# Transposes of embeddings, edges and feed-forward rows moved from TensorE to 32x32 block loads and VectorE, with the split on GpSimd

## The chip, the cores and the metric

The kernel runs on one core of one Trainium2 chip. The metric is the device time of one execution in microseconds, as a median of runs; lower is better. Engines are called as in the profile: PE is TensorE (PEld its weight loads), DVE VectorE, ACT ScalarE, POOL GpSimd, SP SyncE, which here issues all DMAs.

## The reference, cut to what matters

```python
h = jnp.maximum(_layernorm(x, axis=-1), 0.0)          # x: (32, 256, 512)
pe = h                                                # the embeddings
eq, nk, nv = (_lin(pe, w, b) for the n2e weights)     # _lin: x @ w.T + b, 512 -> 512
edge = _attn(eq, nk, nv, adj transposed)              # 8 heads of 64, masked softmax
edge = _ln(edge + pe, norm1_g, norm1_b)
nq = _lin(pe, e2n_q); ek, ev = _lin(edge, e2n_k), _lin(edge, e2n_v)
node = _ln(pe + _attn(nq, ek, ev, adj), norm2_g, norm2_b)
hid = gelu(_lin(node, ffn_w1, ffn_b1))                # 512 -> 2048
out = x + _ln(node + _lin(hid, ffn_w2, ffn_b2), norm3_g, norm3_b)
```

## The kernel before

All matrix products are done in fp32r with every operand split into a high and a low part, so that a product is three matmuls (`three`: hi·hi, hi·lo, lo·hi). The high part is made by ACT or DVE with a cast, the low part by a subtraction.

**Attention stage** (`attention_part`). The 32 batches of 256 nodes pass one after the other through 64 halves. A half (`class Half`) is the attention of one batch in one direction: `att == 1` is n2e (nodes to edges), `att == 2` is e2n (edges to nodes). The steady loop alternates `second_half(k)`, an e2n half, and `first_half(k + 2)`, an n2e half. A half has two quads `q` of four heads; for each, PE makes the scores, DVE takes the masked maxima, ACT the exponentials, PE transposes the probabilities (L622), ACT and DVE split them (L758, L893), PE weighs the values (L639, L640).

PE fills the waits between these steps with the projections of the half that comes next but one or next in the other direction: its `Side`, in eight groups `j`. Groups 0 and 1 are the transposes ("turns") of the side's rows, 128x128 blocks, eight of them: of the embeddings `pe` for an n2e side, of the normalised edges `rows` for an e2n side (L578). ACT and DVE split them into `pe_t_hi/lo` or `edge_t_hi/lo` (L731, L863). Groups 2 to 5 are queries and keys in turn (q, k, q, k), 6 and 7 the values. The turns of the next half's side stand at the end of the half, between `weigh_values(2)` and `weigh_values(3)` (`h.turn`); the other pieces are placed by `SIDE_PIECES`. Two PSUM banks `proj_ps` alternate, so a group waits until the one before last is split.

Each half also ends the one before it: DVE writes the head rows (L920), POOL adds the residual (`residual`, L507), DVE takes the moments (`row_moments`), POOL the power -1/2 (`row_power`, L512), DVE normalises (`normalise`, L954) in the second quad. The embeddings of a coming batch are loaded by SP, get their moments on DVE (`x_moments`), their power on POOL (`x_power`) and their shift on DVE (`x_shifts`), all in an n2e half, and are made by ACT (`x_relu`, L775) after the second quad's `probs_hi`; SP then stores them to DRAM (`store_pe`) and, in the next half, loads them again for the residual. The normalised node rows are stored to `node_rows` (`store_node`). Each engine runs its own list in order, and SP's waits stand in the same list as its DMAs.

**Feed-forward stage** (`feed_forward_part`). 16 passes of 512 rows. In each pass `r`, PE runs 16 times `hidden(r, f)` (12 matmuls of 512 columns) and `outcome(r, f - 1)` (12 more). The rows of the next pass are loaded (`z`), transposed by PE in the last step of the pass in four chunks of four blocks (`transpose_rows`, L1240), scaled by ACT (`rows_raw`, L1304) and split by DVE (`rows_split`, L1330, L1332); `hidden(r + 1, 0)` waits for all four chunks. SP loads the next pass's `z` and `xr` when POOL has finished the pass before and the output stores of that pass have landed.

Of the kernel before, what the change touches and what calls it, by code (L numbers as in the profile page):

```python
# [5 lines left out]
F32 = mybir.dt.float32  # L6
F32R = mybir.dt.float32r
BF16 = mybir.dt.bfloat16
ALU = mybir.AluOpType
# [18 lines left out]
BN_S, BN_A = 6, 2  # L28

# [111 lines left out]
class Side:  # L141

    def __init__(self, att, batch, par):
        self.att, self.batch, self.par = att, batch, par
        self.slot = slot_of(att, batch)
        if att == 1:
            self.first = 0 if isinstance(batch, int) and batch == 0 else 2 * GROUPS * batch - GROUPS
        elif isinstance(batch, int) and batch == B - 1:
            self.first = (2 * B - 1) * GROUPS  # L150
        else:
            self.first = 2 * GROUPS * batch + 2 * GROUPS
# [25 lines left out]
def attention_part(nc, x, adj, adj_t, w, columns, bv1_row, bv2_row, peeled_rows, node_rows, feed):  # L178

    with ExitStack() as ctx:
# [40 lines left out]
        pe_again = sb("pe_again", [P, NT, D])  # L222
        adj_raw = sb("adj_raw", [P, NT, N])
# [48 lines left out]
        s_mask = sem("mask_ready")  # L272
        s_group = sem("proj_group_done")
# [21 lines left out]
        s_passed = {e: sem(f"passed_{e}") for e in ("sp", "pool", "dve")}  # L295

# [38 lines left out]
        def _(sp):  # L335
# [25 lines left out]

            def load_feed(*halves):
# [38 lines left out]
            def half(h):  # L401
                if h.att == 2:
# [14 lines left out]
                    if h.ahead:  # L417
# [7 lines left out]
                        load_x(h.batch + 3, 1 - h.par)  # L425
                    if h.is_before_last:
# [20 lines left out]
                else:  # L447
# [15 lines left out]
        def _(pool):  # L463
# [49 lines left out]

            def project(side):
# [5 lines left out]
            def half(h):  # L520
# [11 lines left out]
                if h.att == 1 and h.ahead:  # L532
                    x_power(h.batch + 1)
                if h.before is not None:
                    row_power(h.before)
                bias_ahead(h)

            def drain(h):
                residual(h)
                row_power(h)  # L540

# [3 lines left out]
        def _(pe_eng):  # L545
# [8 lines left out]
            def group_ready(side, j, m):  # L554

                at_least(pe_eng, s_hi, m - 1)
                at_least(pe_eng, s_lo, m - 1)
                if j == 0:
                    if side.att == 1:  # L560
                        pe_eng.wait_ge(s_pe, side.batch + 1)
                    elif isinstance(side.batch, int) and side.batch == 0:
                        pe_eng.wait_ge(s_ln, 1)
                    else:
                        pe_eng.wait_ge(s_ln, 2 * side.batch)

            def side_piece(side, j, c):

                m, bank = side.first + j, proj_ps[j % 2]
                if c == 0:  # L570
                    group_ready(side, j, m)
                last = None
                if j < 2:
                    chunk = 2 * j + c
# [4 lines left out]
                elif j < 6:  # L579
                    names = ("n2e_q_w", "n2e_k_w") if side.att == 1 else ("e2n_q_w", "e2n_k_w")  # L580
                    name = names[j % 2]
                    edge = side.att == 2 and j % 2 == 1
                    hi, lo = (edge_t_hi, edge_t_lo) if edge else (pe_t_hi[side.par], pe_t_lo[side.par])
                    o = (2 * ((j - 2) // 2) + c) * P
                    for d in range(DC):
                        if (j, c, d) == (2, 0, 2):
                            pe_eng.wait_ge(s_hi, side.first + 2)
                            pe_eng.wait_ge(s_lo, side.first + 2)
# [108 lines left out]
            def half(h):  # L697
                for q in range(QUADS):
# [26 lines left out]
        def _(act):  # L725
            def project_hi(side, j):
                m, bank = side.first + j, proj_ps[j % 2]
                act.wait_ge(s_group, m + 1)
                if j < 2:
                    dst = pe_t_hi[side.par] if side.att == 1 else edge_t_hi  # L730
                    act.activation(dst[:, 2 * j:2 * j + 2, :].rearrange("p c n -> p (c n)"), bank[:, :], ACT.Copy)\  # L731
                        .then_inc(s_hi, 1)
                elif j < 6:
                    pair0 = 2 * ((j - 2) // 2)
# [717 lines left out]
```

## Time and profile before

| | |
|---|---|
| median of 3 runs | 3512.94 us (3511.2 to 3513.44) |
| the profiled execution | 3512.26 us |
| its span in the trace | 3510.5 us |
| PE busy | 3380.7 us (96%) |
| DVE, ACT, POOL busy | 2284.9 us (65%), 1575.0 us (45%), 1004.4 us (29%) |
| DMA queue of SP | 112320 packets, 150.78 MB, 13.1% of 16 engines |

The attention stage takes the first 2048 us or so, the feed-forward stage the rest. A busy engine is not necessarily the bound: the windows below set each engine's busy time beside the length of a stretch, and the timelines show what stands between two instructions. A PE row's duration includes the pipeline, so that the distance from one matmul's start to the next, not the duration, is what a matmul costs.

### The profile page before, as it was taken

The numbers are of one execution on the slowest core, as the hardware profiler recorded it, in microseconds if no ns is written. First come the engines' busy times: TensorE is split into PE (matmuls) and PEld (weight loads), VectorE is DVE, ScalarE is ACT, GpSimd is POOL, SyncE is SP. The second block draws the span as 40 slices with busy tenths as digits, with TensorE's granted clock in tenths as the row PEclk, the third lists the DMA queues.
The fourth block names the chain that finished last, engine by engine and source line by source line (L and its number), as shares of the span: only waits on it lengthen the run. The fifth ranks groups of instructions, "written<-read, shape, count | busy, mean of one in ns | idle before, by whom it ended". The sixth has DMA issues, their size and how long they took to land. (4 is left out here: it accounts for less than half of the span.)

```text
span 3510.5 us, 62128 instructions
## 1 busy us (share of the span) xinstructions
PE 3380.7 (96%) x22312; PEld 3002.3 (86%) x22312; DVE 2284.9 (65%) x5821; ACT 1575.0 (45%) x4254; POOL 1004.4 (29%) x763
## 2 busy tenths in 40 slices
PE   6899999999999999999999659999999999999997
PEld 5899999999999999999999548888888888888886
DVE  4788888888888888888888734444444444444444
ACT  4566666666676666666666521111111111111110
POOL 0222222222222222222222122333333333333334
PEclk8999999999999999999999879999999999999999
DMA  3111110111111111111110231000010001110100
GB/s 111 34 43 49 34 58 31 58 34 58 34 52 40 52 40 44 48 36 56 32 58 25 94 99 36 31 29 28 35 36 33 32 34 37 37 37 37 37 37 24
DMA packets 112618, 154.80 MB, mean 44 GB/s; under 512 B 6976, under 2 KB 56128, under 8 KB 112320
## 3 DMA queue, kind: packets, MB, share of 16 engines
q1 hardware_dynamic: 112320, 150.78, 13.1%
q8 instruction: 193, 3.16, 0.4%
q14 instruction: 105, 0.86, 0.1%
HBM read 100.43 MB, written 50.33 MB: 43 GB/s over the span
## 5 line engine op out<-in xcount | busy, mean ns | idle before, releaser
L550 PE MATMUL proj_ps<-matrices 128*128 128x256 f32 (+1 forms) x2560 | 805.8, 315 | 7.4 <-DVE matrices L863 5.7
L552 PE MATMUL proj_ps<-matrices 128*128 128x256 f32 (+1 forms) x2560 | 781.4, 305 | 0.0
L551 PE MATMUL proj_ps<-matrices 128*128 128x256 f32 (+1 forms) x2560 | 781.1, 305 | 0.0
L1318 ACT ACTIVATE hid<-hid_ps,b_c 128x512 f32<-128x512 f32 x256 | 176.6, 690 | 1177.7 <-PE hid_ps L1254 1177.7
L1350 DVE CAST hid_hi<-hid 128x512 fp32r<-128x512 f32 x256 | 157.1, 614 | 795.7 <-ACT hid L1318 795.7
L550 PEld LDWEIGHTS proj_ps<-matrices 128*128 128x128 f32 x2560 | 489.3, 191 | 41.4 <-issue 5.3
L552 PEld LDWEIGHTS proj_ps<-matrices 128*128 128x128 f32 x2560 | 489.3, 191 | 22.2
L750 ACT ACTIVATE probs<-quad_ps,neg_max 128x256 f32<-128x256 f32 x1024 | 469.8, 485 | 84.3 <-DVE neg_max L887 75.3
L551 PEld LDWEIGHTS proj_ps<-matrices 128*128 128x128 f32 x2560 | 490.2, 191 | 16.4
L887 DVE CUSTOM_DVE_ANT_0 quad_ps<-quad_ps,mask 128x256 f32<-128x256 f32 x1024 | 400.8, 459 | 13.1 <-PE quad_ps L614 11.1
L1252 PE MATMUL hid_ps<-z_t_hi,matrices 128*128 128x512 f32 x1024 | 401.1, 392 | 6.0 <-issue 2.7
L1266 PE MATMUL out_ps<-matrices,hid_hi 128*128 128x512 f32 x1024 | 401.1, 392 | 0.9 <-DVE hid_lo L1352 0.9
L1253 PE MATMUL hid_ps<-z_t_lo,matrices 128*128 128x512 f32 x1024 | 399.4, 390 | 0.0
L1254 PE MATMUL hid_ps<-z_t_hi,matrices 128*128 128x512 f32 x1024 | 399.3, 390 | 0.0
L1267 PE MATMUL out_ps<-matrices,hid_hi 128*128 128x512 f32 x1024 | 398.5, 389 | 0.0
L1268 PE MATMUL out_ps<-matrices,hid_lo 128*128 128x512 f32 x1024 | 398.5, 389 | 0.0
L893 DVE TENSOR_TENSOR probs_t_lo<-quad_ps,probs_t_hi 128x512 fp32r<-128x512 f32 x512 | 338.0, 681 | 4.1 <-ACT probs_t_hi L758 4.0
L769 ACT ACTIVATE heads_part<-heads_ps 64x256 f32<-64x256 f32 x512 | 194.2, 379 | 273.5 <-PE heads_ps L640 142.4
L622 PE MATMUL quad_ps<-ident,probs 128*128 128x128 f32 x2048 | 252.6, 277 | 27.7 <-ACT probs L750 27.7
L758 ACT ACTIVATE probs_t_hi<-quad_ps 128x512 fp32r<-128x512 f32 x512 | 268.0, 638 | 8.9 <-PE quad_ps L622 0.8
L622 PEld LDWEIGHTS quad_ps<-ident,probs 128*128 128x128 f32 x2048 | 231.6, 143 | 41.3 <-ACT probs L750 33.0
L1207 POOL TENSOR_TENSOR rstd<-var,neg_half 128x4 f32<-128x4 f32 x16 | 16.3, 1019 | 857.0 <-DVE var L1366 857.0
(105 smaller groups left out, 6528.3 us busy)
## 6 DMA issues: line engine op xcount, KB each, us to landing
pe<-x SPq DMA_DIRECT2D x32, 512.0 KB, 3.7
pe_rows<-pe SPq DMA_DIRECT2D x32, 512.0 KB, 2.9
pe_again<-pe_rows SPq DMA_DIRECT2D x32, 512.0 KB, 3.9
node_rows<-rows SPq DMA_DIRECT2D x64, 256.0 KB, 3.4
z<-node_rows SPq DMA_DIRECT2D x16, 1024.0 KB, 5.7
xr<-x SPq DMA_DIRECT2D x16, 1024.0 KB, 7.8
out<-xr SPq DMA_DIRECT2D x64, 256.0 KB, 2.0
adj_raw<-adj_t SPq DMA_DIRECT2D x32, 256.0 KB, 2.7
```

Source lines behind the costliest of these rows:

```text
L550: mm(out, stat_hi, mov_hi, start=first, stop=False)
L551: mm(out, stat_hi, mov_lo, start=False, stop=False)
L552: return mm(out, stat_lo, mov_hi, start=False, stop=last)
L622: last = tr(quad_ps[u % QUAD][:, j * N + t * P:j * N + (t + 1) * P], probs[:, u % QUAD, t, j * P:(j + 1) * P], ident[:, :])
L750: last = act.activation(probs[:, u % QUAD, t, :], quad_ps[u % QUAD][:, t * N:(t + 1) * N], ACT.Exp, bias=neg_max[:, u % QUAD, t:t + 1], sc ...
L887: last = dve.tensor_tensor_reduce(s, s, mask[h.slot][:, t, :], -SCALE, 3e38, ALU.add, ALU.min, neg_max[:, u % QUAD, t:t + 1])
L1252: mm(o, feed.w1(0, d, f), z_t_hi[:, d, :], start=d == 0, stop=False)
L1253: mm(o, feed.w1(0, d, f), z_t_lo[:, d, :], start=False, stop=False)
L1254: last = mm(o, feed.w1(1, d, f), z_t_hi[:, d, :], start=False, stop=d == DC - 1)
L1266: mm(o, hid_hi[f % 2][:, s], feed.w2(0, f), start=f == 0, stop=False)
L1267: mm(o, hid_hi[f % 2][:, s], feed.w2(1, f), start=False, stop=False)
L1268: last = mm(o, hid_lo[f % 2][:, s], feed.w2(0, f), start=False, stop=f == FT - 1)
```

## The change

The transposes on PE are taken out for 59 of the 64 sides and for all 16 feed-forward passes. In their place SP loads the rows from DRAM in 32x32 blocks: four DMAs, one for each group of 32 partitions, so that a block lies whole but unturned where its turned form belongs. Every contiguous run of such a DMA is 32 floats, 128 bytes. DVE then turns each block in place of the grid (`dve.transpose`, two instructions of 512 columns for a side, four for a pass). In the attention stage POOL makes the split (`split_turned`: a copy and a subtraction for each half of the side). The edges get a DRAM buffer of their own, `edge_rows`, stored by `store_edge` once normalised.

To make room, `normalise` goes from DVE to POOL, right behind `row_power`; `x_moments` and `x_power` go from the n2e half to the e2n half before it, `x_shifts` and `x_relu` from the second quad to the first, and an e2n side projects both query groups ahead of the keys (q, q, k, k), since the queries read the embeddings and only the keys the edges. DVE turns an n2e side in the second quad of an n2e half, ahead of that quad's splits, and an e2n side at the end of an e2n half. In the feed-forward stage DVE turns one chunk behind each of the splits 10 to 13, ACT scales it one step later, DVE splits all four behind split 15, and `hidden(r + 1, 0)` waits for one chunk at a time. The five sides at the two ends of the schedule (n2e batches 0 to 2, e2n batches 0 and 31) are still turned by PE.

```diff
         if att == 1:
-            self.first = 0 if ... else 2 * GROUPS * batch - GROUPS
+            self.index = max(2 * batch - 1, 0)
...
+        self.by_pe = self.index < 4 or self.index == 2 * B - 1
...
@@ SP
+            def load_blocks(side):
+                if side.att == 1:
+                    sp.wait_ge(s_pe_stored, (side.batch + 1) * 16)
+                    src = peeled_rows[side.batch * N:(side.batch + 1) * N, :]
+                else:
+                    sp.wait_ge(s_edge_stored, side.batch * 16 * NT)
+                    src = edge_rows[:, :]
+                hold(sp, s_passed["sp"])
+                at_least(sp, s_b_lo, side.turned)
+                hold(sp, s_passed["sp"])
+                for b in range(P // BLOCK):
+                    sp.dma_start(blocks[b * BLOCK:(b + 1) * BLOCK, :, :].rearrange("j c (a i) -> j c a i", i=BLOCK),
+                                 src.rearrange("(a j) (c n) -> j c a n", j=BLOCK, c=DC)
+                                 [:, :, :, b * BLOCK:(b + 1) * BLOCK]).then_inc(s_blocks, 16)
+            def store_edge(half):
+                sp.wait_ge(s_ln, half.pos + 1)
...
@@ SP, half of att 2, behind load_x
+                    if h.turn is not None:
+                        store_edge(h.before)
+                        load_blocks(h.turn)
@@ SP, half of att 1, behind store_pe and ahead of store_node
+                    if h.turn is not None:
+                        load_blocks(h.turn)
@@ POOL
+            def normalise(h):
+                pool.wait_ge(s_row_rstd, h.pos + 1)
+                for t in range(NT):
+                    r = rows[h.slot][:, :, t * P:(t + 1) * P]
+                    last = pool.tensor_scalar(r, r, row_mv[:, t, 0:1], row_rstd[:, t:t + 1], ALU.subtract, ALU.mult)
+                last.then_inc(s_ln, 1)
+            def split_turned(side):
...
+                for j in range(2):
+                    raw = blocks[:, 0:2, :] if j else turned[:, :, :]
...
+                    pool.tensor_copy(hi[s], raw).then_inc(s_b_hi, 1)
+                    pool.wait_ge(s_b_hi, side.turned + j + 1)
+                    pool.tensor_tensor(lo[s], raw, hi[s].bitcast(F32), ALU.subtract).then_inc(s_b_lo, 1)
@@ POOL, half
                     residual(h.before)
-                if h.att == 1 and h.ahead:
-                    x_power(h.batch + 1)
-                if h.before is not None:
                     row_power(h.before)
+                    normalise(h.before)
+                if h.att == 2 and h.ahead:
+                    x_power(h.batch + 3)
+                if h.att == 1 and h.turn is not None:
+                    split_turned(h.turn)
                 bias_ahead(h)
+                if h.att == 2 and h.turn is not None:
+                    split_turned(h.turn)
@@ PE, half
                     side_pieces(h, q, 2)
-                    if q == QUADS - 1 and h.turn is not None:
-                        for j, c in TURNS:
-                            side_piece(h.turn, j, c)
                     weigh_values(h, 2 * q + 1)
@@ DVE
+            def turn_blocks(side):
+                dve.wait_ge(s_blocks, (side.turned // 2 + 1) * 16 * (P // BLOCK))
+                for j in range(2):
+                    out = blocks[:, 0:2, :] if j else turned[:, :, :]
...
+                    dve.transpose(out.rearrange("p c n -> p (c n)"),
+                                  blocks[:, 2 * j:2 * j + 2, :].rearrange("p c n -> p (c n)")).then_inc(s_turned, 1)
@@ DVE, half: ahead of side_splits(h, q, 0)
-                    if q == 1 and h.before is not None:
-                        normalise(h.before)
-                    if q == 1 and h.att == 1 and h.ahead:
+                    if q == 0 and h.att == 1 and h.ahead:
                         x_shifts(h.batch + 1)
+                    if q == 1 and h.att == 1 and h.turn is not None:
+                        turn_blocks(h.turn)
+                    if q == 1 and h.att == 2 and h.ahead:
+                        x_moments(h.batch + 3, 1 - h.par)
@@ DVE, half: behind heads_sum(h, 2 * q)
-                    if q == QUADS - 1 and h.turn is not None:
-                        for j in range(2):
-                            project_lo(h.turn, j)
+                    if q == QUADS - 1 and h.att == 2 and h.turn is not None:
+                        turn_blocks(h.turn)
@@ feed-forward, SP: do_pass, behind the waits for the pass before
+                    sp.wait_ge(f_turned, (r + 1) * DC)
+                    load_blocks(r + 1)
                     load(z[nxt], node_rows, r + 1, f_z[nxt])
@@ feed-forward, PE
                 for d in range(DC):
+                    if f == 0:
+                        pe_eng.wait_ge(f_t_hi, r * DC + d + 1)
+                        pe_eng.wait_ge(f_t_lo, r * DC + d + 1)
...
-                    if f == FT - 1 and not last:
-                        transpose_rows(r + 1, 1 - par, i + par, 0)
-                        transpose_rows(r + 1, 1 - par, i + par, 1)
@@ feed-forward, DVE
+            def rows_turn(r, c):
+                if c == 0:
+                    dve.wait_ge(f_blocks, (r + 1) * 16 * (P // BLOCK))
+                dve.transpose(z_t[:, c, :], z_blocks[:, c, :]).then_inc(f_turned, 1)
...
+                    if not last and f >= FT - DC - 2 and f < FT - 2:
+                        rows_turn(r + 1, f - (FT - DC - 2))
```

## Rows read from the trace of the kernel before

**Rows 1.** Windows: stretch, length, busy time (instructions) per engine, clock, DMA share, GB/s.
```profile
981.95:1011.95 30.00, 29.88 (x250) 28.08 (x250) 24.55 (x74) 20.00 (x60) 7.88 (x6) 1.00 0.19 54
1011.95:1041.95 30.00, 29.88 (x249) 28.08 (x248) 26.04 (x80) 21.29 (x62) 8.58 (x7) 1.00 0.11 36
2235.30:2324.70 89.40, 89.26 (x403) 73.73 (x402) 39.12 (x57) 13.83 (x20) 29.80 (x21) 1.00 0.10 36
```

**Rows 2.** Timeline of PE around an attention side's turn: start, duration, line, operation.
```profile
1009.60 0.28 PE L640 MATMUL heads_ps<-probs_t_lo,matrices 128*128 128x256 f32 x1
1009.72 1.35 PE L578 MATMUL proj_ps<-ident,rows 128*128 128x128 f32 x8
1010.82 0.36 PE L639 MATMUL heads_ps<-probs_t_hi,matrices 128*128 128x256 f32 x1
1011.02 0.28 PE L640 MATMUL heads_ps<-probs_t_lo,matrices 128*128 128x256 f32 x1
```

**Rows 3.** Timeline of PE around a feed-forward turn and the end of a pass.
```profile
2327.92 0.39 PE L1268 MATMUL out_ps<-matrices,hid_lo 128*128 128x512 f32 x1
...
2328.95 0.48 PE L1266 MATMUL out_ps<-matrices,hid_hi 128*128 128x512 f32 x1
...
2331.54 0.39 PE L1268 MATMUL out_ps<-matrices,hid_lo 128*128 128x512 f32 x1
2332.06 0.49 PE L1252 MATMUL hid_ps<-z_t_hi,matrices 128*128 128x512 f32 x1
```

**Rows 4.** DMA issues: transfer, count, KB each, median us from issue to landing.
```profile
pe<-x SPq DMA_DIRECT2D x32, 512.0 KB, 3.7
pe_rows<-pe SPq DMA_DIRECT2D x32, 512.0 KB, 2.9
node_rows<-rows SPq DMA_DIRECT2D x64, 256.0 KB, 3.4
n2e_q_b_col<-n2e_q_b_c SPq DMA_DIRECT2D x1, 2.0 KB, 3.1
```

**Rows 5.** Windows, half-microsecond stretches: 2 KB packets, then 512-byte packets.
```profile
1038.50:1039.00 0.50, 0.50 (x4) 0.42 (x4) 0.10 (x1) 0.01 (x1) 0.00 (x0) 1.00 1.03 389
1041.00:1041.50 0.50, 0.50 (x6) 0.50 (x5) 0.49 (x2) 0.50 (x2) 0.00 (x0) 1.00 0.96 290
```

**Rows 6.** Timeline of SP and ACT in the n2e half of rows 1.
```profile
1018.62 2.07 ACT L758 ACTIVATE probs_t_hi<-quad_ps 128x512 fp32r<-128x512 f32 x4
...
1035.78 1.61 ACT L775 ACTIVATE pe<-pe,x_shift,x_rstd 128x512 f32<-128x512 f32 x2
...
1037.97 1.39 SPq L357 DMA_DIRECT2D node_rows<-rows  x2
```

**Rows 7.** Timeline of DVE: end of the e2n half; second quad of the n2e half.
```profile
1010.72 0.86 DVE L904 TENSOR_TENSOR heads_t<-heads_ps,heads_part 64x256 f32<-64x256 f32 x2 [0.43 <-ACT heads_part L769]
...
1032.54 0.20 DVE L911 RECIPROCAL inv_sums<-sums 128x8 f32<-128x8 f32 x1
...
1034.07 0.88 DVE L871 SCALAR_TENSOR_TENSOR k_lo<-proj_ps,e2n_k_b_col,k_hi 128x256 fp32r<-128x256 f32 x2 [0.38 <-ACT k_hi L739]
```

**Rows 8.** Timeline of PE in the n2e half: first matmul of the first value group.
```profile
1036.05 0.40 PE L550 MATMUL proj_ps<-matrices 128*128 128x512 f32 x1
```

**Rows 9.** Timeline of POOL in the e2n half of rows 1.
```profile
996.12 0.72 POOL L512 TENSOR_TENSOR row_rstd<-row_var,neg_half 128x2 f32<-128x2 f32 x1 [1.93 <-DVE row_var L934]
...
1001.59 2.10 POOL L470 TENSOR_SCALAR mask<-adj_raw 128x512 bf16<-128x512 f32 x1 [2.23 <-issue]
```

**Rows 10.** Timeline of DVE with POOL at work, attention; then feed-forward without and with.
```profile
1022.68 1.28 DVE L928 BATCH_NORM_STATS2 x_stats<-pe 128x6 f32<-128x512 f32 x2
...
2260.27 0.43 DVE L1350 CAST hid_hi<-hid 128x512 fp32r<-128x512 f32 x1 [4.29 <-ACT hid L1318]
...
2371.29 1.45 DVE L1350 CAST hid_hi<-hid 128x512 fp32r<-128x512 f32 x1 [2.47 <-ACT hid L1318]
```

**Rows 11.** Timeline of SP in a feed-forward pass: the load of the next pass's rows.
```profile
2365.23 0.41 SPq L1150 DMA_DIRECT2D z<-node_rows  x1
```

More of the change, by code:

```diff
@@ L147, in __init__, with projection @@
         if att == 1:
-            self.first = 0 if isinstance(batch, int) and batch == 0 else 2 * GROUPS * batch - GROUPS
-        elif isinstance(batch, int) and batch == B - 1:
-            self.first = (2 * B - 1) * GROUPS
-        else:
-            self.first = 2 * GROUPS * batch + 2 * GROUPS
+            self.index = max(2 * batch - 1, 0)
+        else:
+            self.index = 2 * B - 1 if batch == B - 1 else 2 * batch + 2
+        self.first = (GROUPS - 2) * self.index - 2
+        self.by_pe = self.index < 4 or self.index == 2 * B - 1
+        self.turned = 2 * min(self.index, 4) if self.by_pe else 2 * (self.index - 4)
+    def projection(self, j):
+        if self.att == 1:
+            return "qk"[j % 2], 2 * ((j - 2) // 2)
+        return "qk"[j // 4], 2 * (j % 2)
 def first_half(k, par, before=True, side=True, ahead=True):
@@ L540, in drain @@
                 row_power(h)
+                normalise(h)
             schedule(setup, project, half, drain)
@@ L948, in row_moments @@
                         s_row_stats, s_row_var, h.pos)
-            def normalise(h):
-                dve.wait_ge(s_row_rstd, h.pos + 1)
-                for t in range(NT):
-                    r = rows[h.slot][:, :, t * P:(t + 1) * P]
-                    last = dve.tensor_scalar(r, r, row_mv[:, t, 0:1], row_rstd[:, t:t + 1], ALU.subtract, ALU.mult)
-                last.then_inc(s_ln, 1)
+            def turn_blocks(side):
+                dve.wait_ge(s_blocks, (side.turned // 2 + 1) * 16 * (P // BLOCK))
+                for j in range(2):
+                    out = blocks[:, 0:2, :] if j else turned[:, :, :]
+                    if j:
+                        dve.wait_ge(s_turned, side.turned + 1)
+                    dve.transpose(out.rearrange("p c n -> p (c n)"),
+                                  blocks[:, 2 * j:2 * j + 2, :].rearrange("p c n -> p (c n)")).then_inc(s_turned, 1)
             def weight_lo(n):
@@ L1043, in half @@
                             head_rows(late, (2 * q - 2 + u % QUAD) % PAIRS)
-                    if q == 0 and h.att == 1 and h.ahead:
-                        x_moments(h.batch + 1, 1 - h.par)
                     side_splits(h, q, 1)
@@ L1050, in half @@
                     heads_sum(h, 2 * q)
-                    if q == QUADS - 1 and h.turn is not None:
-                        for j in range(2):
-                            project_lo(h.turn, j)
+                    if q == QUADS - 1 and h.att == 2 and h.turn is not None:
+                        turn_blocks(h.turn)
                     if h.is_before_last and q in feed.AT_QUADS_BEFORE:
@@ L1068, in drain @@
                 row_moments(h)
-                normalise(h)
             schedule(setup, project, half, drain)
@@ L1100, in feed_forward_part @@
         hid_ps = [ps(f"hid_ps{i}") for i in range(2)]
-        t_ps = [ps(f"t_ps{i}") for i in range(2)]
         out_ps = [ps(f"out_ps{i}") for i in range(RT)]
@@ L1275, in setup @@
             def setup():
-                pe_eng.wait_ge(f_const, 2)
-                for c in range(DC):
-                    transpose_rows(0, 0, 0, c)
                 pe_eng.wait_ge(feed.hi_ready, feed.HALVES)
@@ L1319, in do_pass @@
                         .then_inc(f_hid, 1)
-                if not last:
-                    for c in range(DC):
-                        rows_raw(r + 1, c)
+                    if not last and f >= FT - DC - 1 and f < FT - 1:
+                        rows_raw(r + 1, f - (FT - DC - 1))
             schedule(setup, do_pass, act.Fori)
```

148 lines of the change are left out of this document (85 added, 63 removed).

## The prediction

> **What bounds the kernel now.** I read the engines' windows first, because the shares of the whole span mix two stages. In a steady e2n half, a steady n2e half and a steady feed-forward pass PE is busy 29.88 of 30.00, 29.88 of 30.00 and 89.26 of 89.40 us, at a granted clock of 1.00, which is the 2.4 GHz level [rows 1]. DVE has 24.6 and 26.0 us in the two halves and 39.1 in the pass, ACT and POOL less. So PE is the bound in all three, each instruction taken off it shortens the stage by its start-to-start distance, and the question is what comes late once rows reach PE through DRAM, DVE and POOL. For that I read the timelines of PE around the turns [rows 2, 3], then the DMA rows [rows 4, 5], then the other engines in the same halves [rows 6 to 11].
>
> **What is removed, attention.** Matmuls of 256 columns start 0.12 us apart: L640 at 1009.60, the next instruction at 1009.72. There the eight transposes begin, and the value matmul that would have started starts at 1010.82, 1.10 later; the one behind it comes 0.20 after instead of 0.12 [rows 2]. One turn costs 1.18 us. The pattern repeats in every half from 180 to 1921 us, 59 times, and 59 sides (index 4 to 62) lose it: 59 x 1.18 = 69.7 us.
>
> **What is removed, feed-forward.** A 512-column matmul costs 0.23 us. Between L1268 at 2327.92 and L1266 at 2328.95 stand 1.03 us, so eight transposes cost 0.80, and there are two such groups in a pass. At the end of the pass 0.52 stand between L1268 and L1252, 0.29 too much, the wait for the last chunk's split [rows 3]. The matmuls behind each switch start some hundredths late too. I take 2.1 us for 15 passes, 31.5 us; the most that can be had is 89.4 less 384 x 0.227 = 2.3 us, 34.5 in all; the least is the transposes alone, 24.
>
> **What a block load costs.** No 128-byte run is in this trace, so I bound it. 2 KB packets move at 389 GB/s and 512-byte packets at 290 with all engines busy (DMA share 1.03 and 0.96) [rows 5]. Over 16 engines that is 84 and 28 ns a packet. Floor: the straight line through both, 9 ns and 0.037 ns a byte, gives 14 ns for 128 bytes. Ceiling by the nearest row: as long as a 512-byte packet, 28 ns. A side is 4096 packets, 256 an engine: 3.6 to 7.2 us. Around the data, a load of 512 KB lands in 3.7 us, of which 16 packets of 84 ns an engine are 1.3; 2.4 are fixed [rows 4]. SP's four issues at up to 0.7 us each, as in the two stores [rows 6], overlap the data but set a floor of 2.1 us ahead of the last DMA. So a side's load takes 5.5 to 9.6 us; I take 6.2, near the line, since even 16-byte runs landed in 3.1 us [rows 4].
>
> **Does it fit, n2e half** (times from its start, 1011.95). `x_relu` moves behind the first quad's `probs_hi`, which ends at 8.7 [rows 6]; DVE's late start (below) makes it about 9.5. 1.6 for `x_relu`, 2.9 for the store [rows 4, 6]: 14.1. Load: 20.3. DVE is at the place of the turn at 20.8, behind the reciprocal [rows 7]. The two transposes take 0.64 us each if like the moments, which also read 512 columns from SBUF [rows 10], 0.43 to 1.45 by the casts with POOL idle and busy. At 1.3 they fill the gap that normalise and shift leave ahead of L871, which starts at 22.1 and ends at 23.0; PE wants that split for the first value group at 24.1 [rows 7, 8]. So there is a slack of 1.1, and PE waits only if the load exceeds 6.7 + 1.1 = 7.8 us. Queued behind the waiting DVE are this quad's splits, and behind those PE.
>
> **Does it fit, e2n half** (from 981.95). The power ends at 14.9 [rows 9]. `normalise` on POOL: the only two-operation row there is the mask, 2.1 us for 512 columns, so two cost up to 4.2; the floor is DVE's kind of price, 0.5 each; I take 3.1. Stores of the edges: 0.7 + 3.4 = 4.1 [rows 4, 6]. Load 6.2: 28.3. DVE reaches the turn at 29.6, behind L904 [rows 7]. The transposes end 2.1 us into the next half, where scores now start 1.1 earlier, so maxima start 1.0 later against PE. PE fills that time with three projection pieces of 12 x 0.12 = 1.4 us; what is left of this cover no row shows, at most the 1.1 of the other half, and I take 0.7. PE waits if normalise and load exceed 10.6 + 0.7 = 11.3 us. With 3.1 and 6.2 there are 2 us to spare. POOL's split is four operations, each between the power's 0.7 and the mask's 2.1 us [rows 9], say 1.3: it ends some 6 us into the next half (10 at the worst). The keys want it at 9.3 (1.5 of scores, four pieces of 1.4, 2.1 of transposes), because the queries go first. For n2e sides it ends at about 26 in the half, ahead of the next one. SP and POOL are moved too: `store_node` stands behind the load, ahead of SP's step for the next half; POOL's mask and bias slip behind the splits, but POOL has 7.9 and 8.6 us of work a half and gets some 16 at the most [rows 1].
>
> **POOL beside DVE.** In the feed-forward stage a DVE cast takes 1.45 us with POOL at work and 0.43 without [rows 10]; the moments at 1022.68, with a residual running on POOL, keep 0.64 each. The Trainium skill (SBUF — State Buffer, Who interferes with whom) says that a DVE instruction with two SBUF inputs, or in a two-port mode, and a POOL instruction block each other, and others don't. By that the new POOL work would slow only the transposes, if they use such a mode; DVE's splits here read PSUM. The sum goes by the rows; a slow second transpose (1.45) adds 0.8 us, about the slack.
>
> **Feed-forward fit.** SP may load the next rows at 2365.23 [rows 11]. DVE wants them behind split 10. Split 7 starts at 2371.29 [rows 10], a step is 24 x 0.227 = 5.45 us, so split 10 starts at 2387.6: 22 us, a little more with its own 1.1. A pass has 512 packets an engine, 7.2 to 14.3 us, with the fixed part 9.6 to 16.7: hidden. Transposes on DVE stand in idle time of 4.3 us a step [rows 10]. The very first load is bare: 1 MB in blocks against 1 MB in whole rows (2.4 + 2.7 = 5.1 by the same rows), 4.5 to 11.6 more, and the column vectors queue behind it; the chunk-wise wait gives some 2.7 back, POOL's last normalise adds up to 3.2. I take +5, bounds -2.7 and +12.
>
> **Sum.** The profiled execution took 3512.3 us, span 3510.5, 0.7 under the median. 3512.3 - 69.7 - 31.5 + 5 = 3416.
>
> **Rivals.** *The loads come a little late.* At 28 ns a packet, 9.6 us, and a normalise of 4.2, the n2e half loses 9.6 - 7.8 = 1.8 us and the e2n half 13.8 - 11.3 = 2.5. Some 29 pairs: 125 us, which gives 3541; at 8.5 us and 4.2 it is 0.7 + 1.4, 61 us, 3477. The gain is gone at 3.3 us a pair. For it speaks that no row shows short runs; against it the straight line of rows 5. I take it at 3490, between. *Short runs are slow, the slower side.* If a packet under 512 bytes is moved twice, read and written back, it costs 2 x 28 = 56 ns: 14.3 + 2.4 = 16.7 us. The halves lose 8.9 and 8.5 us, 29 x 17.4 = 505; a pass loses 512 x 0.056 + 2.4 - 23 = 8, x 15 = 120: 4040 us. It decides from about 30 ns a packet, where the loads take 9.9 us and the losses of a pair exceed the gain. The 16-byte runs that landed in 3.1 us speak against it, though only eight an engine. The Trainium skill has the rule for this (DMA: Bandwidth & Descriptors, Specifications): at least 512 B for line rate, below that a read-modify-write. No run yet shows it for loads into SBUF. *Another engine binds at once.* If the 1.2 us off PE are taken up by the maxima-to-exponentials chain that DVE now starts late, attention gains nothing: 3512 - 31.5 + 5 = 3486. DVE's 26.0 of 30.0 speaks for it; against it, that half gives up its moments (1.3 us and more) [rows 10] and its share of the turn's split.
>
> **Chances.** Forecast 0.60, a little late 0.20, short runs slow 0.10, another bound 0.10. The range: below, 3512.3 - 69.7 - 34.5 - 2.7 = 3405; above, 3500, which takes in the third rival and the better half of the first and leaves out the rest. A measurement here can tell 0.2%, 7 us. Faster: 0.60 + 0.10 + 0.14 = 0.84; same 0.02; slower 0.14.
>
> **What would show it.** Right: halves of 28.8 us, PE busy throughout; passes of 87.3; a load landing 5.5 to 7.8 us behind its first issue; DVE's transposes waiting for no DMA. Wrong: PE idle ahead of L622 in n2e halves (the e2n load was late) or ahead of the first value group (the n2e load), with DVE waiting for the blocks' DMA; a POOL normalise over 2.1 us an operation; transposes over 1.5 us; DMA shares near 1.0 for ten microseconds a half.

## The result and the profile after

The changed kernel took 3411.6 us (median of 4 runs, 3407.57 to 3413.72) beside 3512.82 for the kernel before: 0.9711 of it (95% interval 0.9694 to 0.9728; a ratio with brackets below is the same, against the kernel before timed beside that run), within the range and 4 us under the forecast of 3416. Its profiled execution took 3413.7 us, span 3411.8.

| term | forecast | from the two traces |
|---|---|---|
| attention stage | -69.7 | -68.2 |
| feed-forward passes to the end | -31.5 | -35.7 |
| feed-forward start | +5 | +5.2 |
| sum, against 3512.3 | 3416 | 3413.6 |

The attention stage is counted up to PE's last transposes of the heads, the start from there to its first feed-forward matmul. In the kernel before these are the rows below; the changed kernel's, at 1963.74 and 1997.95, stand under "The feed-forward start".

```profile
2031.96 0.69 PE L648 MATMUL heads_ps<-ident,heads_t 128*128 128x128 f32 x2 [9.97 <-DVE heads_t L904]
2061.00 0.76 PE L1252 MATMUL hid_ps<-z_t_hi,matrices 128*128 128x512 f32 x1 [2.50 <-DVE z_t_lo L1332]
```

From the page: busy time of the engines, and the DMA packets.

```profile
PE 3284.4 (96%) x21584; PEld 2926.9 (86%) x21584; DVE 2271.8 (67%) x5757; ACT 1506.8 (44%) x4136; POOL 1485.2 (44%) x1125
...
DMA packets 521788, 217.48 MB, mean 64 GB/s; under 512 B 385472, under 2 KB 465344, under 8 KB 521536
...
q1 hardware_dynamic: 521536, 214.24, 23.9%
```

PE has 96.3 us less work, and the span is 98.7 us shorter. The windows of an e2n half, the n2e half behind it and a feed-forward pass answer to [rows 1] (stretch, length, busy time per engine, clock, DMA share, GB/s):

```profile
949.45:978.29 28.84, 28.84 (x243) 27.25 (x242) 24.03 (x75) 18.92 (x58) 11.72 (x9) 1.00 0.33 83
978.29:1007.13 28.84, 28.84 (x243) 27.24 (x242) 25.17 (x75) 20.09 (x60) 20.11 (x17) 1.00 0.26 66
2261.72:2348.76 87.04, 87.04 (x385) 72.10 (x384) 41.51 (x62) 13.85 (x20) 29.80 (x21) 1.00 0.18 49
```

The halves went from 30.00 to 28.84 us and the pass from 89.40 to 87.04; PE is busy throughout, at the same clock. 87.04 is 384 x 0.2267, so a pass holds its matmuls and nothing else.

How the blocks come in time, from the timelines of POOL, SP and DVE in these two halves (start, duration, line, operation, idle time ahead and what ended it):

```profile
964.45 4.15 POOL L566 TENSOR_SCALAR rows<-rows,row_mv,row_rstd 128x512 f32<-128x512 f32 x2
...
968.69 1.21 SPq L402 DMA_DIRECT2D edge_rows<-rows  x2
972.34 3.82 SPq L394 DMA_DIRECT2D blocks<-edge_rows  x4
...
979.12 0.71 DVE L1035 STREAM_TRANSPOSE turned<-blocks 128x512 f32<-128x512 f32 x1
979.87 0.71 DVE L1035 STREAM_TRANSPOSE blocks<-blocks 128x512 f32<-128x512 f32 x1
...
979.97 0.61 POOL L581 CAST matrices<-turned 128x512 fp32r<-128x512 f32 x1 [5.10 <-DVE turned L1035]
...
993.00 3.20 SPq L394 DMA_DIRECT2D blocks<-pe_rows  x4
...
999.04 0.71 DVE L1035 STREAM_TRANSPOSE turned<-blocks 128x512 f32<-128x512 f32 x1
```

The edges' load is issued 22.9 us into the e2n half and DVE turns them at 29.7 (forecast 29.6); the embeddings' load is issued 14.7 into the n2e half and turned at 20.8 (forecast 20.8). The second transpose keeps its 0.71 us though POOL casts beside it. Over all 59 sides the last packet lands 5.4 us (e2n) and 5.6 us (n2e) behind the first issue in the median, 5.1 at the least and 6.9 at the most, and that is 1.3 and 0.8 us ahead of DVE's transpose; DVE waits 1.1 us for blocks in the whole stage.

One load by itself: the packets of 972.3 to 978.5, and their share of 16 engines.

```profile
DMA packets 4161, 0.54 MB, mean 87 GB/s; under 512 B 4160, under 2 KB 4160, under 8 KB 4160
...
q1 hardware_dynamic: 4160, 0.52, 54.3%
```

6.2 us x 0.543 x 16 / 4160 is 12.9 ns a packet, where the straight line through [rows 5] had given 14.

### The profile page after: what moved, and what is told of

Its sections match the earlier page's. It is cut to its first block and busy times, and to the rows that moved or that the text cites. A ratio compares the mean times of both kernels' runs of the same rounds, so it can differ in the third digit from the quotient of the medians.

```text
span 3411.8 us, 61442 instructions
## 1 busy us (share of the span) xinstructions
PE 3284.4 (96%) x21584; PEld 2926.9 (86%) x21584; DVE 2271.8 (67%) x5757; ACT 1506.8 (44%) x4136; POOL 1485.2 (44%) x1125
## 5 line engine op out<-in xcount | busy, mean ns | idle before, releaser
L703 PE MATMUL quad_ps<-ident,probs 128*128 128x128 f32 x2048 | 253.3, 277 | 27.3 <-ACT probs L830 27.2
L566 POOL TENSOR_SCALAR rows<-rows,row_mv,row_rstd 128x512 f32<-128x512 f32 x128 | 267.7, 2100 | 6.7
```

## Experiments

### The two parts alone

**Attention only**: the feed-forward part of the kernel before behind the attention part of the changed one.

> The attention stage as changed, the feed-forward stage as before. My theory (PE is the bound in both stages, and each gives back what is taken off PE there, nothing more): the attention stage gives what the two traces show, 2031.96 - 1963.74 = 68.2 us up to PE's last transpose of the heads; the feed-forward start and passes are as before: 3512.8 - 68.2 = 3444.6 us, passes of 89.4 us. The feed-forward part then adds, by difference, 3444.6 - 3411.6 = 33 us. Rival (the gains overlap, as when the block loads of the feed-forward stage or its freed ACT and PE work help elsewhere): a time more than 7 us off 3444.6.

3469.8 us (0.9881 [0.9866, 0.9896]): 25 us over the sum. The attention stage is as expected, the passes are not. PE where its loop over the passes begins anew, first in the kernel before, then here:

```profile
2420.80 0.39 PE L1268 MATMUL out_ps<-matrices,hid_lo 128*128 128x512 f32 x1
2421.77 0.49 PE L1252 MATMUL hid_ps<-z_t_hi,matrices 128*128 128x512 f32 x1 [0.58 <-issue]
```
```profile
2352.61 0.39 PE L1347 MATMUL out_ps<-matrices,hid_lo 128*128 128x512 f32 x1
2356.92 0.79 PE L1331 MATMUL hid_ps<-z_t_hi,matrices 128*128 128x512 f32 x1 [3.91 <-issue]
2357.51 0.63 PE L1332 MATMUL hid_ps<-z_t_lo,matrices 128*128 128x512 f32 x1
```

"issue" means that nothing that the profile shows was waited for. The same instructions have 0.97 us from start to start in one kernel and 4.31 in the other, and in the latter the granted clock falls, as the window of the next 5 us shows (columns as above):

```profile
2356.90:2361.90 5.00, 4.98 (x12) 3.93 (x13) 0.00 (x0) 0.00 (x0) 0.00 (x0) 0.50 0.00 0
```

The matmuls there start 0.43 apart instead of 0.23, the 1.2 GHz level. The loop holds two passes, so this comes at every second one: at 0.66 to 1.10 us in the kernel before, where the end of a pass inside the loop has 0.52 [rows 3], at 3.4 to 4.3 here, and slow matmuls follow four times of five.

**The same, with the loop's code moved.** Fulfilled waits ahead of the loop put it where it stands in the kernel before, counted from the 16 KB packets in which the trace shows instructions arriving.

```diff
             def setup():
+                for _ in range(454):
+                    pe_eng.wait_ge(f_const, 2)
                 pe_eng.wait_ge(f_const, 2)
```

> attention_only (the attention stage as changed, the feed-forward stage as before) took 3469.8 us, 25 more than expected. Its trace puts this into PE's loop over the feed-forward passes: where the loop begins anew PE stands still for 3.3 to 4.1 us with nothing to wait for, and the twelve matmuls behind start 0.43 apart instead of 0.23; the kernel before has 0.93 to 0.97 between the same two matmuls and no slow ones. Theory (the position of the loop's code decides): gaps of some 0.5 to 1 us where the loop begins anew, passes of 89.4 us in the mean, 3444.6 us. Rival (the changed attention stage itself, its transfers or its POOL and DVE work, disturbs the loop): 3469.8 us, as before.

```profile
2373.28 0.39 PE L1347 MATMUL out_ps<-matrices,hid_lo 128*128 128x512 f32 x1
2374.27 0.49 PE L1331 MATMUL hid_ps<-z_t_hi,matrices 128*128 128x512 f32 x1 [0.60 <-issue]
```

PE's rows of this run: the stall is gone, and the passes inside the loop take 89.25 to 89.80 us. The total is 3465.0 (0.9864 [0.9849, 0.9879]) because the waits delayed the first matmul by 21 us. The same waits behind the attention stage's last transposes:

> The run before this one with fulfilled waits (attention_shifted) brought PE's loop back to gaps of 0.5 to 1.0 us and passes of 89.25 to 89.8, but its waits were in the way at the feed-forward start: the first matmul came 21.5 us later than in attention_only, so the total stayed at 3465. Here 452 such waits (the loop begins 176 instructions past a block again) stand at the end of the attention stage, behind the last transposes of the heads, in the 18 us in which PE waits for the stage to end. Theory (position of the code, and nothing else between attention_only and the sum): 3444.6 us, up to 3 more if the waits last longer than the 18 us. Rival: 3460 or more, something else in the new attention stage delays the feed-forward stage.

3449.9 us (0.9826 [0.9808, 0.9843]). The waits still outlasted their cover: 31.4 us stand between the last transposes of the heads and the first of the rows, 25.5 in the run without waits. Less these 5.9 it is 3444.0, the sum. So the 25 us go with the position of the loop's code: in both runs that put the loop where the kernel before has it, the stalls are gone. A run with as many waits and the loop left where it was has not been made; that the waits by themselves do nothing to the loop rests on the kernel before, which has this position without them.

**Feed-forward only**: the attention part of the kernel before, the feed-forward part of the changed one.

> The attention stage as before, the feed-forward stage as changed. Theory: attention ends as before (last transpose of the heads at 2032); the start takes the 34.2 us of the changed kernel less the 3.1 that normalise on POOL costs there: 31.1; the passes take 87.04: 2032 + 31.1 + 1413.9 + 1.8 = 3479 us, and with attention_only the two parts add up to the whole. PE's loop begins 83 instructions past a block here, a position that no run has had; if it is a bad one, gaps of some 4 us and slow matmuls stand where the loop begins anew, and the time is up to 25 us longer, 3504. Rival (freed DVE or POOL time of the attention stage is needed for passes of 87.04): passes over 87.3.

3479.4 us (0.9912 [0.9894, 0.993]), as expected, with no gap where the loop begins anew. Against the 3511.8 beside them the attention stage is worth 3511.8 - 3444.0 = 67.8 and the feed-forward stage 32.4, together 100 of the whole's 101.2. Executions of one kernel differ by several us, so within that the parts add up, and apart from the position of the code no run shows that one depends on the other.

### How much room the loads have

**Half of, then all block DMAs in runs of 64 bytes**: same bytes, more issues and packets.

```diff
                 for b in range(P // BLOCK):
-                    sp.dma_start(...)
+                    run = BLOCK // 2 if b < HALVED else BLOCK      # HALVED: 2, then 4
+                    for i in range(0, BLOCK, run):
+                        sp.dma_start(... [:, :, :, i:i + run], ... [:, :, :, b * BLOCK + i:b * BLOCK + i + run])
```

> The changed kernel, but two of the four block DMAs of an attention side are halved, into two of 64-byte runs each: the same bytes, six DMAs and 6144 packets instead of four and 4096. In the trace of the changed kernel an issue takes SP 0.68 us and the last DMA lands 5.5 us behind the first issue (median of the 59 sides); two more issues make it 6.9. Theory of the prediction (PE has cover behind DVE's place: it waits only if the n2e load exceeds 7.8 us and, with the 4.15 us that normalise measured, the e2n load exceeds 11.3 - 4.15 = 7.15): no loss, 3411.6 us, DVE waits some 0.5 us a side for the blocks and PE for nothing. Rival A (no cover: what DVE waits, PE waits): the blocks land 0.9 us ahead of DVE in the median, so 0.5 x 59 = 30 us, 3442. Rival B (the short runs, not the issues, are the price, and 64-byte runs cost twice): the load is over 9 us and the time over 3470.

> The changed kernel with all four block DMAs of an attention side halved: the same bytes in eight DMAs and 8192 packets of 64 bytes. By 0.68 us an issue the load takes 5.5 + 4 x 0.68 = 8.2 us. Theory of the prediction: the n2e half loses 8.2 - 7.8 = 0.4 us and the e2n half 8.2 - 7.15 = 1.05; 29 pairs of 1.45 are 42 us: 3454 us, with PE idle ahead of the scores' transposes in n2e halves and ahead of the second value group. Rival A (no cover): 8.2 - 5.5 - 0.9 = 1.8 us x 59 = 106 us, 3518. Rival C (the cover is wider than I put it): within 7 us of 3411.6.

3434.1 us (0.978 [0.9765, 0.9795]) and 3517.8 us (1.002 [1.0011, 1.0029]). The loads took 7.0 and 8.6 us in the median, near the 6.9 and 8.2 expected; an issue of 1024 packets keeps its 0.67 us. But PE lost far more than the prediction's cover allows (the cover is how long DVE may be late before PE has to wait). What DVE waited for in the second run, from the view of the tile `blocks` (total, times), and what PE waited for there, against the changed kernel's waits (total, times, longest):

```profile
  DMA blocks<-pe_rows: 67.7, 29
  DMA blocks<-edge_rows: 59.2, 30
```
```profile
PE quad_ps L706 <- ACT probs L833: 55.8, 103, 12.8
PE proj_ps L629 <- DVE k_lo L953: 43.9, 28, 2.7
```
```profile
PE quad_ps L703 <- ACT probs L830: 27.2, 14, 12.9
```

29 pairs take 100 us more than in the changed kernel (61.07 against 57.62 us a pair, from one POOL power to the next but one). The waits above account for 72 of them: 43.9 ahead of a value group, which belong to the n2e loads, and 55.8 - 27.2 = 28.6 ahead of the transposes of the probabilities, which belong to the e2n loads. The view counts too little, because a PE row's duration covers part of a delay. An e2n turn of the second run on DVE, and PE in the n2e half behind it:

```profile
971.93 0.71 DVE L1038 STREAM_TRANSPOSE turned<-blocks 128x512 f32<-128x512 f32 x1 [2.24 <-DMA blocks<-edge_rows]
...
975.40 0.66 PE L706 MATMUL quad_ps<-ident,probs 128*128 128x128 f32 x4 [0.33 <-ACT probs L833]
976.31 0.66 PE L706 MATMUL quad_ps<-ident,probs 128*128 128x128 f32 x4 [0.26 <-ACT probs L833]
977.22 0.66 PE L706 MATMUL quad_ps<-ident,probs 128*128 128x128 f32 x4 [0.25 <-ACT probs L833]
```

The groups of four transposes start 0.91 us apart, where four of them take 0.44 in the changed kernel (16 in 1.75, below), and the view counts 0.25 to 0.33 of each delay. PE's instructions stand in the same order in both traces, so the distances from start to start can be set side by side. In this half PE loses 1.97 of the 2.24 us that DVE waited. Over the 29 pairs it loses 48 us ahead of the transposes, of 55 that DVE waited for edges there, and 52 ahead of the value group, of 65. The cover is 0.27 us in an e2n half (median) and 0.54 in the n2e half behind it. In the first run, where the pairs lose 22 us of the 43.5 that DVE waits, it is the same 0.27 in the e2n halves, and up to 0.78 in n2e halves whose e2n load was in time. The prediction's cover, 0.7 and 1.1, was too wide in both. Rival A had none and was nearer, but that its 3518 was met is in part luck: it counted 106 us of waiting on DVE, and there were 127, of which PE lost 100. Why so little, from ACT and PE in the changed kernel, in the n2e half behind an e2n turn:

```profile
927.02 0.50 ACT L830 ACTIVATE probs<-quad_ps,neg_max 128x256 f32<-128x256 f32 x1
927.38 0.24 ACT L830 ACTIVATION_READ_ACCUMULATOR probs<-quad_ps,neg_max 128x1 f32 x1
```
```profile
926.64 1.91 PE L703 MATMUL quad_ps<-ident,probs 128*128 128x128 f32 x16
928.39 0.27 PE L729 MATMUL heads_ps<-ident,heads_t 128*128 128x128 f32 x1
```

The quad's last exponentials are done at 927.62. PE makes 16 transposes in 1.75 us and wants these for the last four, at 926.64 + 12 x 0.109 = 927.95. The chain of maxima and exponentials that starts behind DVE's turn is at most 0.3 us ahead of PE, not 0.7.

The packets of an e2n load of the second run, from 1023.5 to 1033.0, and their share of 16 engines:

```profile
q1 hardware_dynamic: 8320, 0.52, 58.9%
```

That is 9.5 us x 0.589 x 16 / 8320 = 10.8 ns for 64 bytes, beside 12.9 for 128, so Rival B is out: the shorter runs did not cost double.

### What the moves around it are worth

**Normalise back on DVE**, first in the second quad, as in the kernel before:

```diff
 POOL, half and drain
-                    normalise(h.before)
 DVE, half, ahead of side_splits(h, q, 0)
+                    if q == 1 and h.before is not None:
+                        normalise(h.before)
 DVE, drain
                 row_moments(h)
+                normalise(h)
```

> The changed kernel with one part undone: normalise stands on DVE again, first in the second quad, instead of on POOL. Theory: the move to POOL is what brings the edges' load in time. In the changed kernel POOL ends the edges' normalise at 968.60 in the e2n half that begins at 949.45 (2.08 an instruction); DVE comes to the second quad's place at 969.77 and needs 1.0 us, so the store is issued 2.1 us later. The blocks land 1.3 us ahead of DVE in the median of the e2n halves, so DVE waits 0.8 us; by the runs with halved DMAs PE then loses all but 0.3 of it: 0.5 us x 29 = 15 us; with the scatter of the loads up to 25. The n2e half has 1.1 us between k_lo and the value group that wants it, and 1.0 more on DVE just fits. 3427 us, 3412 to 3445. Rival (the move brings nothing, 1.0 us on DVE is as good as 4.2 on POOL): 3411.6.

3438.4 us (0.9788 [0.9774, 0.9803]), 27 more than the changed kernel, at the upper part of the range. From the view of the tile `blocks`:

```profile
  DMA blocks<-edge_rows: 27.9, 30
```

DVE waits 0.93 us in every e2n half (0.8 expected), and the 29 pairs lose 28 us. From start to start 19.5 of them stand ahead of the transposes of the probabilities, which is again what DVE waited less 0.27 a half. Another 6.4 stand ahead of the value group of the n2e halves, where DVE waits for no blocks: there the 1.0 us of normalise on DVE does not quite fit, though that had been expected. The last normalise, on DVE as well, gives 4.5 back at the feed-forward start. What costs DVE 1.0 us and POOL 4.15 is cheaper on POOL, because on DVE it stands late in the queue: the edges' store is issued 7.2 us behind POOL's power instead of 5.1 (medians).

**Queries and keys in turn** (q, k, q, k) for e2n sides; the two waits that depend on the order follow it:

```diff
     def projection(self, j):
-        if self.att == 1:
-            return "qk"[j % 2], 2 * ((j - 2) // 2)
-        return "qk"[j // 4], 2 * (j % 2)
+        return "qk"[j % 2], 2 * ((j - 2) // 2)
```

> The changed kernel with one part undone: an e2n side projects query, key, query, key again instead of both query groups ahead of the keys. Theory: the reordering is what hides the edges' split. In the changed kernel PE starts the third piece of the n2e half at 925.16, 4.6 us from its start, and reaches that piece's third block of rows at 925.85; POOL has the first half of the edges' split at 924.3 and the second at 926.2. As the first key group that piece would wait 0.37 us for the second half: 0.37 x 29 = 11 us, 3422 us, and the pair of halves 58.0 instead of 57.67. If the late loads of some sides count, up to 25 us. Rival (the reordering brings nothing, the split is early enough anyhow): 3411.6, pairs of 57.67.

3426.3 us (0.9758 [0.9744, 0.9771]), 14.7 more. The wait is where it was expected, 0.3 us at a time, from PE's waits:

```profile
PE proj_ps L624 <- POOL matrices L581: 8.5, 30, 0.4
```

A pair takes 58.13 instead of 57.62 us, 0.51 longer. From start to start nearly all of it stands at this matmul; the view counts 0.28. The reordering pays for its part of the change.

The other moves (the embeddings' moments, power, shift and `x_relu`, and the split on POOL) were not undone one by one, so what each is worth is not shown.

### The feed-forward start

**Column vectors ahead of the whole rows:**

```diff
                 load_blocks(0)
-                load(z[0], node_rows, 0, f_z[0])
                 for dst, src in ((gain2_c, gain2_col), (bias2_c, bias2_col), (b1_c, b1_col)):
                     sp.dma_start(dst[:, :], src).then_inc(f_columns, 16)
+                load(z[0], node_rows, 0, f_z[0])
```

> The changed kernel, but at the feed-forward start the three column vectors are loaded between the blocks and the whole rows instead of behind both. In the changed kernel DVE has turned the first chunk at 1992.3, but ACT may scale it only when the columns have landed, at 1995.8. Theory: the columns' issues move up by 1.4 us and their packets come ahead of the 1 MB of whole rows; they land by 1992.5 or so, ACT starts 3.3 us earlier, PE's first matmul too: 34.2 us from PE's last transpose of the heads to the first matmul become 31, and the time is 3408 us. Rival (it is the fixed part of a transfer behind 1 MB of blocks that counts): the columns land within 1 us of 1995.8, no gain. The time can't tell 3 us, the trace can.

**That, the last normalise on DVE, and the last moments ahead of the last weights:**

```diff
 POOL, drain
-                normalise(h)
 DVE, drain
-                for m in feed.AT_END:
-                    feed_lo(m)
+                feed_lo(feed.AT_END[0])
                 row_moments(h)
+                normalise(h)
+                feed_lo(feed.AT_END[1])
```

> The changed kernel with the start of the feed-forward stage shortened in three places: the columns loaded ahead of the whole rows, the very last normalise on DVE instead of POOL, and the last moments and this normalise ahead of the low part of the last weights on DVE. Theory (each step of the chain from PE's last transpose of the heads to the first feed-forward matmul counts in full): the columns give 3.3 us; the normalise 4.15 - 1.0 = 3.1; the moments started at 1972.05 and could at 1968.5, when the residual is done, 3.5. Together 9.9 us, a gap of 24.3 us instead of 34.2 and 3401.7 us. Rival (the low part of the weights, which now comes last, holds PE instead): it ends at 1974 at the latest, so it should not; if the gain is under 5 us, another step of the chain, the stores of the node rows or the start of the stage, holds it.

PE's last transposes of the heads and first feed-forward matmul, in the changed kernel, with the columns first, and with all three:

```profile
1963.74 0.69 PE L729 MATMUL heads_ps<-ident,heads_t 128*128 128x128 f32 x2 [10.11 <-DVE heads_t L983]
1997.95 0.76 PE L1328 MATMUL hid_ps<-z_t_hi,matrices 128*128 128x512 f32 x1 [33.52 <-DVE z_t_lo L1403]
```
```profile
1962.78 0.69 PE L729 MATMUL heads_ps<-ident,heads_t 128*128 128x128 f32 x2 [10.09 <-DVE heads_t L983]
1993.88 0.77 PE L1328 MATMUL hid_ps<-z_t_hi,matrices 128*128 128x512 f32 x1 [30.41 <-DVE z_t_lo L1403]
```
```profile
1960.11 0.69 PE L728 MATMUL heads_ps<-ident,heads_t 128*128 128x128 f32 x2 [10.01 <-DVE heads_t L982]
1984.13 0.77 PE L1335 MATMUL hid_ps<-z_t_hi,matrices 128*128 128x512 f32 x1 [23.34 <-DVE z_t_lo L1410]
```

The gap is 34.2, 31.1 and 24.0 us (31 and 24.3 expected): the columns count in full, and so do the three steps together; the other two were not run apart. 3406.1 us (0.9695 [0.9681, 0.9708]) and 3399.3 us (0.9676 [0.9663, 0.969]). The last is 12 us under the changed kernel and beats both; 10.2 of them are the gap.

## Why the prediction was right, step by step

**What bounds the kernel**: right. PE's distances of [rows 1] shrank by what was taken off PE, and each part alone gave its own share.

**Attention, 59 x 1.18 = 69.7**: right in size; 1.4 us of it were given back where no turn is. POOL's power of the last full n2e half and of the last half, before and after (start, duration, line, operation, idle time and what ended it):

```profile
1954.57 0.71 POOL L512 TENSOR_TENSOR row_rstd<-row_var,neg_half 128x2 f32<-128x2 f32 x1 [1.93 <-DVE row_var L934]
...
2042.40 0.71 POOL L512 TENSOR_TENSOR row_rstd<-row_var,neg_half 128x2 f32<-128x2 f32 x1 [5.68 <-DVE row_var L934]
```
```profile
1884.98 0.72 POOL L560 TENSOR_TENSOR row_rstd<-row_var,neg_half 128x2 f32<-128x2 f32 x1 [1.93 <-DVE row_var L1013]
...
1973.94 0.72 POOL L560 TENSOR_TENSOR row_rstd<-row_var,neg_half 128x2 f32<-128x2 f32 x1 [5.43 <-DVE row_var L1013]
```

The lead is 69.6 us at the first and 68.5 at the second. In between ACT and DVE wait for the feed-forward weights' DMAs, which come no sooner (ACT 6.72 us at 1938.46 and 3.96 at 1958.24, 6.94 and 4.08 at the same places before); that stretch isn't bound by PE, and the prediction counted every turn as if it were.

**Feed-forward, 2.1 x 15 = 31.5**: mis-sized. Up to the last pass it was 35.5, 2.36 a pass; even the bound of 2.3 was too low. The prediction read one pass end [rows 3], and it was one inside the loop. Where the loop begins anew another 0.14 to 0.58 stands, 1.8 us in the five places, and the changed kernel has none of it. The rest is 0.7 in the first pass (92.50 against 89.65) and 0.1 in most others: a pass inside the loop went from 89.25 to 87.04, which is 2.21 and not 2.1, in the hundredths behind each switch.

**Feed-forward start, +5**: right, 34.2 against 29.0, and by the causes named: columns queued behind the rows (3.1 by experiment) and POOL's last normalise.

**Block load, 14 ns and 6.2 us**: near: 12.9 ns, 5.4 and 5.6 us. The term for a side's POOL split was 5.2 us and is 3.8 (two casts of 0.61, two subtractions of 1.29). The transposes take 0.71, not 0.64. POOL's normalise is the term at the edge: 4.15 where 3.1 was taken and 4.2 was the bound.

**The room**: the step that failed. The prediction gave DVE's place a cover of 1.1 us in the n2e half (a load of up to 7.8 us) and of 0.7 in the e2n half. The experiments with 64-byte runs show 0.5 to 0.8 in the n2e half and 0.27 in the e2n half, and the one with normalise on DVE shows the same 0.27. Where the blocks land was right, in the e2n half by luck: 28.3 us into the half, forecast and measured, because normalise, 1.1 us longer than taken, was made up for by the load, 0.8 faster, and the store, 0.4 faster. With DVE there at 29.7 and a cover of 0.27, some 1.6 us were to spare and not 2. ([rows 8] shows the second value group's first matmul, not the first group's; it is the one that waits for the split of L871, so its time was the right one.) The forecast held, with less to spare than it said: at 8.6 us a load the gain is gone, as the first rival had it at 3.3 us a pair (3.45 measured, 6.8 us slower than before).

**Rivals.** Loads a little late: excluded by the slack of the 59 sides. Short runs slow: excluded, 12.9 ns for 128 bytes and 10.8 for 64, against 27 for 512-byte packets (28 x the share of 0.96 in [rows 5]), is no doubling. (The 9.9 us at its turning point is 10.1 by its own terms, 256 x 30 ns + 2.4.) The Trainium skill (DMA: Bandwidth & Descriptors, Specifications) puts the line rate at 512 B and more, with a read-modify-write below. The first half agrees: 128 B in 12.9 ns on 16 engines is 159 GB/s against the 290 of [rows 5]. For a read-modify-write the loads here show no sign. Another engine binds: excluded by PE's 28.84 of 28.84 us. POOL beside DVE: the transposes keep 0.71 us beside POOL's casts.

## What to carry to other kernels

Where one engine is busy throughout a stage, an operation that another engine can do in its gaps is worth its start-to-start distance on the bound engine, and the question is only whether its replacement lands ahead of the place where an in-order queue wants it: measure that slack for every side, since here it was 1 us, and of what DVE waited PE was spared only 0.3 to 0.8 us. Measure what the bound engine lost from start to start, since the view of the waits showed 72 of 100 us. The choice of engine for a helper goes by when it ends in its queue, not by how long it takes: 4.15 us on an idle POOL beat 1.0 us on a queued DVE. When one part of a change is timed alone, compare the untouched part's rows as well: moved code alone cost 25 us here.

## What the runs showed of the hardware that was not expected

**The position of a loop's code.** PE's loop over the feed-forward passes stood at four positions, in instructions past a block of 256 (16 KB), and the stall where it begins anew went with them: 205 past and ending in the eighth block, 2.9 to 3.8 us over the 0.52 at a pass end inside the loop, and slow matmuls behind it; 176 past, also in the eighth block, 0.1 to 0.6; some 80 to 120 past, where 1624 instructions instead of 1688 end in the seventh, none (feed-forward only and the changed kernel). The trace shows the 16 KB packets, at 2350.6 and 2354.0 around the stall at 2352.8 to 2356.9. It also shows how the two loops differ. About one turn of the loop in the kernel before, 2420 to 2590, and in the changed kernel, 2360 to 2530:

```profile
q8 instruction: 8, 0.13, 0.3%
```
```profile
DMA packets 19776, 8.39 MB, mean 49 GB/s; under 512 B 16704, under 2 KB 16704, under 8 KB 19776
...
q1 hardware_dynamic: 19776, 8.39, 18.1%
```

The loop that ends in the eighth block fetches eight packets in every turn, its own code again; in the one that ends in the seventh, all packets are data's. So the 1.8 us that the passes gained where the loop begins anew probably come of the shorter code; no run takes that apart from the transposes' own removal. The Trainium skill (Runtime: NRT & Kernel Launch, Instruction fetch mechanics) says that instructions are refilled in blocks of 16 KiB in sequence and that a taken branch to a block that isn't held waits for its fetch; the trace agrees with that. Why 205 stalls so much longer than 176 is open, and which positions are good was not tried beyond these four.

**An issue costs by packets, not by bytes.** SP's issue of 1024 packets takes 0.67 us at 128 bytes and at 64, and 2048 packets take twice that, from SP's timeline at the feed-forward start:

```profile
1982.87 5.45 SPq L1235 DMA_DIRECT2D z_blocks<-node_rows  x4
```

With four DMAs a side the last one starts 2.05 us behind the first; 2.05 and its own 3.4 us to landing make up the load, while the packets fill 54% of the engines' time. In the run with all DMAs halved the load is 3.1 us longer, and the last issue starts 5.3 us behind the first instead of 2.05. So issues set the pace, and halving the runs cost by its issues.
